# Sorting the edges as two half lists in a graph layer with experts, and moving one of its two products

### Which function is being tuned?

```python
def gnn(X, row, col, W_root, W_neigh, b):          # X = layernorm(x)
    deg = segment_sum(ones, row); denom = maximum(deg, 1)
    neigh_mean = segment_sum(X[col], row) / denom
    H = relu(X @ W_root + neigh_mean @ W_neigh + b)
    diffs = abs(H[row] - H[col]) ** 2
    return tanh(segment_sum(diffs, row) / denom)
x = x + gnn(layernorm(x), ...)
x = x + moe(layernorm(x))                           # 8 experts, the best 2 of each node
```

### What does the change do?

The edges are cut into two lists of 416 chunks, each sorted by itself on 128 x 512 keys. The first list is sorted before the gathers. The second is sorted by the same VectorE code between the adds of the first list's entries, 0.44 steps of the sort to an entry; a step is two instructions over 256 columns. Each list crosses the block ends by itself, so there are 464 entries in each list and 928 in all, in both passes. Ahead of the first pass only the neighbour product is made (256 columns) and stored in seven groups; the root product is made in the first pass while the second list's entries run: VectorE normalizes the block again, TensorE turns and multiplies it, and VectorE copies the turned block and adds the bias. The counting is split as well, part of it between the blocks and part of it in the first pass. The experts' weights are loaded after the second list is sorted, since the sort's scratch moves out of the gather ring into their place.

```diff
-CHUNKS = -(-N_EDGES // (P * TURN)) * TURN
-ENTRIES = CHUNKS + BLOCKS - 1
+LISTS = 2
+LIST_CHUNKS = -(-N_EDGES // (LISTS * P * TURN)) * TURN
+LIST_ENTRIES = LIST_CHUNKS + BLOCKS - 1
+CHUNKS = LISTS * LIST_CHUNKS
+ENTRIES = LISTS * LIST_ENTRIES
-ROW_BITS = 10
+ROW_BITS = 9
+TURN_AT_BLOCK = (38, 42, 46)
+TURN_AT_ENTRIES = (18, 20, 22)
+SORT_PACE = 0.44
...
-                mm(bank[par], left[:, 0, :], wrn_sb[:, 0, :], start=True, stop=False)
-                mm(bank[par], left[:, 1, :], wrn_sb[:, 1, :], start=False, stop=True).then_inc(xw_done, 1)
+                mm(bank[par][:, 0:D], left[:, 0, :], wrn_sb[:, 0, D:2 * D], start=True, stop=False)
+                mm(bank[par][:, 0:D], left[:, 1, :], wrn_sb[:, 1, D:2 * D], start=False, stop=True).then_inc(xw_done, 1)
...
+            def root_half(u, h):
+                if not isinstance(u, int) or 2 <= u < BLOCKS + 2:
+                    add_root(u - 2, h)
+                if not isinstance(u, int) or 1 <= u < BLOCKS + 1:
+                    turned_norm(u - 1, 1 - h, early=isinstance(u, int) and u < 3)
+                if not isinstance(u, int) or u < BLOCKS:
+                    norm_again(u, h, early=isinstance(u, int) and u < 2)
+
+            def root_turn(i):
+                for h in range(2):
+                    root_half(2 * (i - ENTRY_TURNS) + h, h)
+                    add_half(i, h, 0, D, D + 1, False)
...
+            sort = sorted_list(1)
+            credit, turns, ended = [-4.0], [0], [False]
+
+            def sort_some(k):
+                if turns[0]:
+                    if k >= TURN * TURN_AT_ENTRIES[turns[0] - 1] + GROUP + 1:
+                        turns[0] = 0
+                    return
+                credit[0] += SORT_PACE
+                while credit[0] >= 1 and not turns[0] and not ended[0]:
+                    credit[0] -= 1
+                    turns[0] = next(sort, -1)
...
+            for i in range(ENTRY_TURNS):
+                if i == TABLE_TURN + 1:
+                    make_tables(1)
...
+                for h in range(2):
+                    add_half(i, h, 0, D, D + 1, i == 0 and h == 0, sort_some)
```

More of the change, by code:

```diff
@@ L216, in gnn_moe @@
         deg = sb("deg", [P, BLOCKS], f32)
-        neg_half = counts
+        neg_half = sb("neg_half", [P, BLOCKS], f32)
         rden = sb("rden", [P, BLOCKS], f32)
@@ L317, in _ @@
+            for g in range(5):
+                store_xw(g)
+            tables(0)
+            store_xw(5)
+            store_xw(6)
+            tables(1)
+            sp.wait_ge(lists_done, LISTS)
+            for k in range(2):
+                sp.dma_start(w1_sb[:, :, k, :], w1[:, k * P:(k + 1) * P, :].rearrange("e p f -> p e f")).then_inc(w_ffn, 16)
+                sp.dma_start(w2_sb[:, :, k, :], w2[:, k * P:(k + 1) * P, :].rearrange("e p f -> p e f")).then_inc(w_ffn, 16)
             for g in range(TGRP):
@@ L434, in gather_pass @@
                     gather_turn(table, base, i)
+            for g in range(TGRP):
+                pool.wait_ge(xw_stored[g], 16)
+                if g < TGRP - 1:
+                    pool.memset(rows[:, g * TBLK:(g + 1) * TBLK, D:2 * D + 1], 0.0).then_inc(rows_zero, 1)
             gather_pass(xw_dram, 0)
@@ L512, in total, with count @@
                 act.activation(row, row, ACT.Identity, accum_out=sums[:, ds(t, 1)]).then_inc(sums_done, 1)
+            def count(n, b, step, first=False):
+                if not first:
+                    act.wait_ge(counts_ready, step - 1)
+                act.activation(side_out[:, b % 2, :], src_i[:, n * LIST_CHUNKS:(n + 1) * LIST_CHUNKS], ACT.Sign,
+                               bias=below[:, ds(b, 1)], accum_out=counts[:, n, ds(b, 1)]).then_inc(counts_ready, 1)
             act.wait_ge(below_set, 1)
             act.wait_ge(s_edges, 64)
[L516 to L520, removed]
+            early_counts = cuts - COUNTS_AT_BLOCK + 2
+            for b in range(early_counts):
+                count(0, b, b, first=b < 2)
             act.wait_ge(s_x[0], 16)
@@ L564, in _, with two_blocks @@
             products(0, 0)
-            with act.Fori(1, BLOCKS // 2) as i:
+            def two_blocks(i):
                 normed(2 * i + 1, 1)
@@ L571, in _ @@
                 products(2 * i, 0)
+            with act.Fori(1, COUNTS_AT_BLOCK // 2) as i:
+                two_blocks(i)
+                for u in range(2):
+                    b = 2 * (i - 1) + u
+                    act.wait_ge(counts_ready, early_counts + b - 1)
+                    act.activation(side_out[:, u, :], src_i[:, 0:LIST_CHUNKS], ACT.Sign, bias=below[:, ds(early_counts + b, 1)],
+                                   accum_out=counts[:, 0, ds(early_counts + b, 1)]).then_inc(counts_ready, 1)
+            with act.Fori(COUNTS_AT_BLOCK // 2, BLOCKS // 2) as i:
+                two_blocks(i)
             copy_tr(BLOCKS - 1, 0)
@@ L618, in half, with counted @@
                             put_when_used(*for_half)
[L620 to L631, removed]
-            act.wait_ge(tab_loaded, 16 * 4)
-            stage_pass(0, False)
+                return half
+            def counted(i):
+                for u in range(3):
+                    b = 3 * (i - 1) + u
+                    act.wait_ge(counts_ready, cuts + b - 1)
+                    act.activation(side_out[:, u % 2, :], src_i[:, LIST_CHUNKS:CHUNKS], ACT.Sign, bias=below[:, ds(b, 1)],
+                                   accum_out=counts[:, 1, ds(b, 1)]).then_inc(counts_ready, 1)
+            act.wait_ge(sort_ready, 1)
+            put(0, 0)
+            put(0, 1)
+            act.wait_ge(xw_stored[TGRP - 1], 16)
+            act.copy(rows[:, (TGRP - 1) * TBLK:BLOCKS, D:2 * D + 1],
+                     zero_col[:, :].unsqueeze(2).to_broadcast([P, TBLK, D + 1])).then_inc(rows_zero, 1)
+            act.wait_ge(tab_loaded, 16 * 4)
+            half = stage_pass(0, False)
+            half(0, 0, None)
+            half(0, 1, (0, 0))
+            with act.Fori(1, COUNT_TURNS) as i:
+                half(i, 0, (i - 1, 1))
+                counted(i)
+                half(i, 1, (i, 0))
+            with act.Fori(COUNT_TURNS, LIST_TURNS - 1) as i:
+                half(i, 0, (i - 1, 1))
+                half(i, 1, (i, 0))
+            act.wait_ge(sort_ready, LISTS)
+            act.wait_ge(tab_loaded, 16 * 8)
+            last = CHUNKS // TURN - 1
+            with act.Fori(LIST_TURNS - 1, last) as i:
+                half(i, 0, (i - 1, 1))
+                half(i, 1, (i, 0))
+            half(last, 0, (last - 1, 1))
+            half(last, 1, None)
             for g in range(TGRP):
@@ L639, in _ @@
                 act.activation(block_rows, block_rows, ACT.Relu).then_inc(h_made, 1)
-            stage_pass(CHUNKS, True)
+            half = stage_pass(CHUNKS, True)
+            put(0, 0)
+            put(0, 1)
+            half(0, 0, None)
+            half(0, 1, (0, 0))
+            with act.Fori(1, last) as i:
+                half(i, 0, (i - 1, 1))
+                half(i, 1, (i, 0))
+            half(last, 0, (last - 1, 1))
+            half(last, 1, None)
             def tanhs(g):
@@ L809, in turn_squares, with ask_turn, exchange_turned @@
                 now[0] = 1 - now[0]
-            def exchange_turned(first_bank, reach, first, n):
-                pairs = ps[:, 512 * first_bank:512 * first_bank + SORT_COLS].rearrange("p (g c d) -> p g c d", c=2, d=reach)
+            def ask_turn(n):
+                assert now[0] == TURN_FROM[n]
+                dve.wait_ge(sort_step, done[0])
+                v.sem_inc(key_ready, 1)
+            def exchange_turned(reach, first, n, turns):
+                pairs = bank[TURN_BANK[n]].rearrange("p (g c d) -> p g c d", c=2, d=reach)
                 above = upper_half.rearrange("p (g d) -> p g d", d=reach)
                 new = key[1 - now[0]].rearrange("p (g c d) -> p g c d", c=2, d=reach)
-                dve.wait_ge(sort_step, done[0])
-                v.sem_inc(key_ready, 1)
-                dve.wait_ge(half_copied, 2 * (n + 1))
+                dve.wait_ge(key_turned, turns)
+                step(v.tensor_copy(above, pairs[:, :, 1, :]))
                 for c, op in ((0, ALU.min), (1, ALU.max)):
@@ new lines, in sorted_list @@
+            def sorted_list(n):
+                first, stop = n * LIST_CHUNKS, (n + 1) * LIST_CHUNKS
+                now[0] = 0
+                dve.wait_ge(sort_step, done[0])
+                step(v.scalar_tensor_tensor(key_i[1][:, 0:LIST_CHUNKS], src_i[:, first:stop], NODE_BITS, dst_i[:, first:stop],
+                                            ALU.logical_shift_left, ALU.bitwise_or))
+                real = min(EDGE_COLS, stop) - first
+                step(v.tensor_scalar(key_i[0][:, real:], sign_i[:, real:], KEY_LAST, None, ALU.bitwise_or))
+                step(v.tensor_tensor(key_i[0][:, 0:real], key_i[1][:, 0:real], based_i[:, 0:real], ALU.bitwise_or))
+                if real < LIST_CHUNKS:
```

(207 more changed lines are left out.)

265 lines of the change are left out of this document (125 added, 140 removed).

### What does the profiler show before the change?

One profiled execution on the slowest core, in us unless ns is written; L12 is line 12 of the kernel. 1 busy time (PEld: TensorE's weight loads), 2 busy tenths in 40 slices (PEclk: granted clock), 3 DMA queues, 4 the chain that ended last, 5 costly groups with the idle time before them and its releaser, 6 DMA issues.

```text
span 2940.2 us, 41795 instructions
## 1 busy us (share of the span) xinstructions
PE 2191.4 (75%) x5750; PEld 969.7 (33%) x5751; DVE 2076.4 (71%) x5210; ACT 731.4 (25%) x1986; POOL 1862.1 (63%) x1914
## 2 busy tenths in 40 slices
PE   0584787888888778757888998989888943478771
PEld 0242333333333334322222222222222223256660
DVE  9976656566566666668778777777778779865445
ACT  9751000000000000013333333333333344222220
POOL 0004777777777777767777777777777743157771
PEclk9995767666666776768999999999999965589995
DMA  5012333333333333344333333333333343123338
GB/s 165 7 55 90 104 105 105 104 104 104 105 105 104 105 105 104 105 136 127 105 105 105 105 105 105 105 105 105 105 105 105 105 127 124 41 66 102 100 100 280
DMA packets 161452, 311.75 MB, mean 106 GB/s; under 512 B 38738, under 2 KB 100882, under 8 KB 161428
## 3 DMA queue, kind: packets, MB, share of 16 engines
q0 software_dynamic: 90240, 246.54, 28.9%
q1 hardware_dynamic: 71188, 64.98, 6.9%
HBM read 271.56 MB, written 39.84 MB: 106 GB/s over the span
## 4 chain that ended last, share of the span: by engine, by line
POOL 31%; DMA 24%; issue 18%; DVE 10%; PE 9%; ACT 3%; ACTq 3%; POOLq 1%; DVEq 1%; SPq 0%
POOL ring L428 31%; DMA ring<-xw_rows,stage 9%; DMA ring<-h_rows,stage 9%; DMA ring<-x_rows,stage 4%; DVE ring L797 3%; PE ps L1282 3%; ACTq L601 2%; PE ps L1357 2%; PE ps L1240 1%; PE ps L1241 1%; ACT stage L595 1%; DMA ring<-pick_rows 1%; PE ps L1346 1%; DVE ring L997 1%; DVE big L1042 0%
## 5 line engine op out<-in xcount | busy, mean ns | idle before, releaser
L1282 PE MATMUL ps<-ring,onehot 128*128 x3520 | 1776.5, 613 | 362.6 <-ACTq L616 152.2
L903 DVE TENSOR_TENSOR rows<-rows,ps 128x257 f32 (+1 forms) x1760 | 978.3, 556 | 625.3 <-PE ps L1282 616.1
L1282 PEld LDWEIGHTS ps<-ring,onehot 128*128 128x128 f32 x3520 | 661.7, 227 | 1477.0 <-issue 1461.2
L428 POOL DMA_INDIRECT ring<-xw_rows,stage x832 | 790.0, 950 | 501.8 <-ACT stage L595 278.5
L428 POOL DMA_INDIRECT ring<-h_rows,stage x832 | 787.6, 947 | 258.4 <-issue 227.9
L890 DVE TENSOR_SCALAR onehot<-iota_row,erow,nblk 128x128 f32<-128x128 f32 x1792 | 647.9, 363 | 2.0 <-issue 1.0
L614 ACT ACTIVATE ring<-ring 128x256 f32<-128x256 f32 x832 | 346.1, 416 | 658.2 <-DMA ring<-h_rows,stage 658.2
L595 ACT COPY stage<-idx_i 128x8 int32 (+1 forms) x208 | 40.8, 197 | 1039.7 <-PE ps L1282 678.1
L472 POOL DMA_INDIRECT ring<-x_rows,stage x108 | 107.8, 998 | 101.1 <-ACT stage L703 77.0
L797 DVE TENSOR_TENSOR ring<-ring 128x512 f32<-128x512 f32 x256 | 165.7, 689 | 4.4
L490 POOL DMA_INDIRECT pick_rows<-ring,stage x108 | 107.6, 997 | 35.5 <-issue 31.7
(11 more groups left out here) (178 smaller groups left out, 1126.7 us busy)
## 6 DMA issues: line engine op xcount, KB each, us to landing
ring<-xw_rows,stage POOLq DMA_INDIRECT x832, 2.7
ring<-h_rows,stage POOLq DMA_INDIRECT x832, 2.7
ring<-pick_rows SPq DMA_DIRECT2D x14, 896.0 KB, 8.5
xw_rows<-rows SPq DMA_DIRECT2D x1, 6272.0 KB, 20.5
h_rows<-rows SPq DMA_DIRECT2D x7, 896.0 KB, 4.2
x_rows<-ring SPq DMA_DIRECT2D x7, 896.0 KB, 4.0
rows<-in_x SPq DMA_DIRECT2D x6, 896.0 KB, 10.9
ring<-h_rows SPq DMA_DIRECT2D x6, 896.0 KB, 6.6
```

The source lines that it names most:

```text
L428: pool.indirect_dma_start(ring[:, (slot + 1) % TURN, 0:D], None, table, bass.IndirectOffsetOnAxis(ap=stage[:, h, c:c + 1], axis=0))\
L903: v.tensor_tensor(row, row, bank[(GROUP * h + c) % ACC_BUFS][:, 0:width], ALU.add).then_inc(added, 1)
L1282: mm(bank[s % ACC_BUFS][:, 0:width], onehot[:, h, c, :], ring[:, ds(chunks[c] % TURN, 1), 0:width].rearrange("p a d -> p (a d)"), start=Tr ...
```

### How fast was the old version?

| What | Value |
|---|---|
| Time, median of three runs | 2947.4 us (2945.8 to 2950.68) |
| Profiled execution: time, span | 2941.99 us, 2940.2 us |
| VectorE, ScalarE, GpSimd, TensorE busy, share of the span | 71%, 25%, 63%, 75% |
| ScalarE counting 49 block ends over 832 columns | 973 ns each, from 8 us on |
| ScalarE per block ahead of the first pass: normalize, copy the turned block, copy the product (512 columns) | 601, 357, 586 ns |
| ScalarE per block, sums and squares | 400, 493 ns |
| TensorE clock granted, 350 to 600 us; 1400 to 1900 us | 0.69; 1.00 |
| GpSimd busy, 600 to 900 us | 227.19 of 300 us, 240 gathers |

### What was predicted before the run?

The prediction took both passes to be bound by GpSimd's gathers, one per 1.252 us, so the time follows the first gather's start; 2947 - 95 (start) + 15 (sort) + 7 (root product) + 8 (second pass) = 2882 us, range 2850 to 2925 us.

### Did it help?

Change in run time: -2.7%.

The changed kernel took 2867.9 us (median of four runs, 2866.17 to 2870.67) against 2947.78 us for the kernel before (2945.8 to 2950.68): ratio 0.9725, 95% interval 0.9713 to 0.9737. About 80 us are gone.

| From | To | Before, us | After, us | Difference |
|---|---|---|---|---|
| start | first gather of pass 1 | 252.62 | 160.19 | -92.4 |
| first gather of pass 1 | its last gather | 1042.23 | 1054.96 | +12.7 |
| last gather of pass 1 | first gather of pass 2 | 33.90 | 33.76 | -0.1 |
| first gather of pass 2 | its last gather | 1039.86 | 1043.18 | +3.3 |
| last gather of pass 2 | end | 571.6 | 572.3 | +0.7 |

The account below looks back on a forecast made before the run.

Parts of the forecast that it names:

- The start: Ahead of the first gather: products end near 150 us, first gather starts near 158 us, 95 us gained.
- What the sort costs the gathers: First pass, second list being sorted: VectorE needs 1.28 us per gather against 1.252, about break-even; 15 us allowed with bubbles.
- The root products' 7 us: The root product adds TensorE work at a middling clock: 7 us lost.
- The second pass's 8 us: Second pass: TensorE needs 1.19 us per gather against 1.252, still under but close: 8 us lost.
- The sum: Whole kernel: 2947 - 95 + 15 + 7 + 8 = 2882 us, range 2850 to 2925 us.
- The way to end slower: First list: sort steps stall TensorE, VectorE limits at 1.55 us a gather, +125 us, about 2975 us; slower given 0.10.

### Why was the prediction right, and which of its terms were not?

The main cause of the measured outcome: the first gather starts at 160.2 us instead of 252.6 us, and both passes go on at GpSimd's pace of about 1.25 us a gather, so 75.8 of the 92.4 us reach the end of the profiled execution. Half of the sorting is hidden behind gathers, and the products ahead of them are half as wide. With both lists sorted ahead of the gathers, in the same code otherwise, the kernel took 2962.5 us, ratio 1.0051 to the kernel before: the gain of the lists is the overlap. The two parts help each other. The half lists alone, with the root product back ahead of the pass, gave a first gather at 185.6 us and ratio 0.9819, the root product alone, with one long sort, 237.1 us and 0.9942. They move the start by 67.0 and 15.6 us alone and by 92.4 us together, as each shortens one of two paths that both must end.

- **The start: right in sum, with one part too large.** The prediction had the products end near 150 us and the first gather come near 158 us, 95 us gained. Measured: 153.9 and 160.2 us, 92.4 us gained. It had the blocks of the products begin 35 us earlier and take 25 us less. They began 39.9 us earlier (first turn of a block at 70.3 us, 110.2 us before) and took only 13.4 us less up to the last copy of a product (83.6 against 97.1 us): 24 counts of 0.64 us, 15 us in all, now run between them. That the two errors nearly cancel is luck. The prediction took an exchange over half the columns at 0.8 us the pair, from the durations of two adds of different width; it was 0.76.
- **What the sort costs the gathers: about the size, for another reason.** The prediction put VectorE at break-even while it sorts the second list beside the gathers, 1.28 us of work per gather against 1.252, and allowed 15 us. VectorE was not at its limit: 79.42 us busy for 78 gathers (300 to 400 us), 1.02 us each, and its adds went on waiting for TensorE. The step that failed is the sum of mean durations. An add and a one-hot last 0.42 and 0.36 us, but neighbours overlap: back to back, as where both lists were sorted ahead, the adds start 0.59 us apart.

```profile
283.36 0.41 DVE L987 TENSOR_TENSOR rows<-rows,ps 128x257 f32 x1
283.69 0.34 DVE L974 TENSOR_SCALAR onehot<-iota_row,erow,nblk 128x128 f32<-128x128 f32 x1
283.95 0.42 DVE L987 TENSOR_TENSOR rows<-rows,ps 128x257 f32 x1
```

  The pass did lose 12.7 us, so the 15 us came near by luck; nearly all of it went to the sort's steps: with the second list left unsorted the pass took 1041.8 us. They slow the gathers because they read two operands from SBUF. With one operand of each exchange taken from PSUM and VectorE's work otherwise the same (the second list is then not sorted), the mean gather while they run went from 983 back to 949 ns and the pass from 1055.0 to 1044.5 us. The Trainium skill, "SBUF — State Buffer", section "Who interferes with whom", says that a VectorE instruction with two SBUF inputs contends with a GpSimd instruction that reads SBUF, and that the one that comes second blocks; the trace agrees for the gathers, if a gather's reading of its indices is such an instruction: 37 of 832 took over 1.1 us, 2 with the PSUM operand. An exchange that comes second shows no wait here: 69 pairs that begin while a gather runs take 0.75 us on the mean, 39 others 0.76 us. The same section of the Trainium skill tells of a probe in which `tensor_tensor` did not stall a DMA; here it lengthens indirect gathers by up to 0.28 us (0.95 to 1.23), and the measurement decides.
- **The root products' 7 us: not there.** With the root product in the pass and the second list's sort left out, the first pass took 1041.8 us, against 1042.2 us before; with the root product alone moved it took 1040.1 us. The prediction gave 7 us to TensorE's added work at a middling clock. The clock rose instead, as the last section shows.
- **The second pass's 8 us: mostly not there.** The prediction gave 8 us to the 48 further entries on TensorE. The pass took 3.3 us more (1043.2 against 1039.9 us). But on one chip two kernels with 928 entries, one with the root product back ahead and one with the second list unsorted, took 1039.8 and 1040.0 us, and one with 880 took 1040.2 us. On another chip two with 928 took 1042.2 us each. The entries show no cost; chips differ by 2.2 to 2.4 us, and what the 3.3 us are stays open.
- **The sum.** Forecast -95 + 15 + 7 + 8 = -65 us, measured -80 by the medians. The range of 2850 to 2925 us held 2867.9 because the start, the largest term, was right to 2.6 us; the additions, 30 us in the forecast and 16.6 us in the traces, were too large by some 13 us.
- **The way to end slower**, by 125 us over the first list, needed sort steps that hold up TensorE, up to 1.55 us a gather. The first 400 gaps of the changed first pass took 513.7 us, 1.284 us each, far from that price.

### What carries over to other kernels?

Where one engine sets the pace of a long pass, work on other engines hides behind it, and what counts is what still stands ahead of the pass: look for every path that must end there, since shortening one shows only up to the next. For whether an engine has room, take its busy time in a window, or start-to-start spacing, rather than a sum of mean durations. And when VectorE works beside gathers that GpSimd issues, count the instructions with two SBUF operands; one operand in PSUM cost VectorE nothing here (413 against 418 ns) and gave some 10 us of the pass back. That run left the second list unsorted, so a sort that keeps this gain is not shown.

### What did the runs show of the hardware?

The delay was already in the trace before the change. There the bias was added in the first pass from two SBUF operands, 49 times, and 11 gathers took over 1.1 us: the first of the pass, and ten that begin during such an add. Two of these, in the timeline of the kernel before:

```profile
636.07 0.42 DVE L925 TENSOR_TENSOR rows<-rows,hi_room 128x256 f32 x1
...
636.10 1.21 POOL L428 DMA_INDIRECT ring<-xw_rows,stage  x1 [0.30 <-issue]
...
692.81 0.42 DVE L925 TENSOR_TENSOR rows<-rows,hi_room 128x256 f32 x1
...
692.85 1.19 POOL L428 DMA_INDIRECT ring<-xw_rows,stage  x1 [0.30 <-issue]
```

With the root product alone moved, this add reads its product from PSUM, and one gather of the 832 took over 1.1 us, the first.

TensorE got more work in the pass and was not busier for it. In the windows of the changed kernel (columns: PE, PEld, DVE, ACT, POOL busy with counts, granted clock, DMA share, GB/s), the second line is where the root products run:

```profile
300.00:350.00 50.00, 38.88 (x85) 19.38 (x86) 39.72 (x121) 4.96 (x17) 38.42 (x39) 0.73 0.35 102
...
900.00:1000.00 100.00, 76.52 (x251) 47.38 (x249) 71.96 (x212) 1.97 (x10) 75.89 (x80) 0.88 0.36 105
```

TensorE is busy 78% and 77% of the time, with 1.7 and 2.5 matmuls per us. The granted clock went from 0.73 to 0.88 of full speed, a mean of the levels 1.2 and 2.4 GHz, and the pass's own products took 458 ns each from 700 to 1150 us, against 592 ns in the kernel before from 400 to 1200 us, at a clock of about 0.69. The kernel with the root product alone moved shows both in one pass: from 400 to 600 us, with the root products, TensorE did 465 matmuls in 143.6 us of busy time at a clock of 0.91; from 1000 to 1200 us, without them, 341 in 165.5 us at 0.66. So the clock rose with the added work, and the added work took no more busy time.
